# Dummy matmuls in five openings of an eight-core graph network kernel, and a reordering of its first layer

**Trace summary.** How to read it: one execution, slowest core, us unless ns; L and a number is a source line. 1 busy time by engine, 2 the same in 40 slices (tenths; PEclk the granted TensorE clock), 3 DMA queues, 4 the chain that set the end, 5 groups by cost and what they waited for, 6 DMA issues and landing times. The chain is left out here.

```text
span 482.5 us, 6345 instructions; the slowest of 8 cores (477.1 to 482.5 us)
## 1 busy us (share of the span) xinstructions
PE 412.9 (86%) x2152; PEld 311.6 (65%) x2154; DVE 372.0 (77%) x593; ACT 327.5 (68%) x514; POOL 247.1 (51%) x197
## 2 busy tenths in 40 slices
PE   4888879999949999999999999999898875893991
PEld 3645658768726787878787878788655664632650
DVE  6676978999867989999898989899647877636113
ACT  4368887996236888889888989889645841863231
POOL 4429978995816044666666565656626004361001
PEclk9997999999957999999999999999999995997896
DMA  6994200000000232111112122211200000000000
GB/s 153 289 171 99 43 2 0 1 0 1 2 0 0 23 23 23 18 21 15 22 16 24 22 24 22 23 22 25 23 1 0 1 0 1 2 0 0 1 0 22
DMA packets 14242, 13.68 MB, mean 28 GB/s; under 512 B 8642, under 2 KB 9858, under 8 KB 14210
## 3 DMA queue, kind: packets, MB, share of 16 engines
q1 hardware_dynamic: 11906, 6.99, 10.7%
q0 software_dynamic: 2304, 6.29, 5.9%
HBM read 15.08 MB, written 0.29 MB: 32 GB/s over the span
## 5 line engine op out<-in xcount | busy, mean ns | idle before, releaser
L1062 DVE TENSOR_TENSOR heads_PTl<-heads_T_ps,heads_PTh 128x512 fp32r<-128x512 f32 x128 | 83.6, 685 | 8.5 <-ACT heads_PTh L955 8.4
L1057 DVE CUSTOM_DVE_ANT_0 heads_neg<-heads_S_ps,program_mask 128x1024 f32<-128x1024 f32 x64 | 77.7, 1216 | 10.7 <-PE heads_S_ps L860 10.1
L964 ACT ACTIVATE heads_P<-heads_neg,heads_nmax 128x1024 f32<-128x1024 f32 x64 | 74.1, 1158 | 14.3 <-DVE heads_nmax L1057 11.8
L955 ACT ACTIVATE heads_PTh<-heads_T_ps 128x512 fp32r<-128x512 f32 x128 | 68.9, 589 | 13.5 <-PE heads_T_ps L872 13.3
L860 PE MATMUL heads_S_ps<-heads_x_cols,heads_y_st 128*128 128x512 f32 x256 | 72.6, 409 | 3.5 <-DVE heads_y_st L1020 2.6
L263 POOL TENSOR_TENSOR first_y<-first_y,first_e 128x1024 f32<-128x1024 f32 x29 | 69.7, 2428 | 6.5 <-ACT first_e L522 5.9
L872 PE MATMUL heads_T_ps<-program_ident,heads_P 128*128 128x128 f32 x512 | 68.4, 274 | 2.1 <-DVE heads_PTl L1062 2.0
L872 PEld LDWEIGHTS heads_T_ps<-program_ident,heads_P 128*128 128x128 f32 x512 | 59.4, 140 | 13.1 <-DVE heads_PTl L1062 5.0
L860 PEld LDWEIGHTS heads_S_ps<-heads_x_cols,heads_y_st 128*128 128x128 f32 x256 | 48.6, 194 | 19.4 <-DVE heads_y_st L1020 5.7
L883 PE MATMUL heads_O_ps<-heads_PTh,heads_x_rows 128*128 128x512 f32 x128 | 56.1, 438 | 1.9 <-DVE heads_att L1031 1.9
L1008 POOL TENSOR_TENSOR heads_cat<-heads_pos,heads_leak 128x512 f32<-128x512 f32 x14 | 18.0, 1288 | 65.6 <-ACT heads_leak L980 65.6
(11 more groups left out here) (359 smaller groups left out, 800.2 us busy)
## 6 DMA issues: line engine op xcount, KB each, us to landing
program_adjT<-in_adjT_dram POOLq DMA_DIRECT2D x8, 512.0 KB, 8.2
heads_rB<-row_dram SPq DMA_DIRECT2D x15, 256.0 KB, 6.1
program_mask<-in_adj_dram POOLq DMA_DIRECT2D x8, 256.0 KB, 17.4
program_wT<-in_WhT_dram SPq DMA_DIRECT2D x2, 256.0 KB
program_w_twice<-in_L_gnn_Wh_dram SPq DMA_DIRECT2D x2, 256.0 KB
program_x<-in_x_dram SPq DMA_DIRECT2D x1, 256.0 KB, 4.0
first_y<-in_HT_dram SPq DMA_DIRECT2D x1, 256.0 KB, 5.1
first_raw_h<-in_H_dram SPq DMA_DIRECT2D x1, 256.0 KB, 5.6
```

Source lines behind the costliest of these rows:

```text
L955: act.activation(PTh[n % 4][:, :], t_bank(t_item(n // 8, n % 8))[:, :], ACT.Copy).then_inc(pt_hi, 1)
L964: act.activation(P[c % 2][:, i % 4, :], neg[i % 2][:, :], ACT.Exp, bias=nmax[:, i % 2, :], scale=-1.0, accum_out=den[c % 2][:, i % 4:i % 4 ...
L1057: dve.tensor_tensor_reduce(neg[i % 2][:, :], S_ps[r % 2][:, :], k.mask[:, i, :], -1.0, 3.0e38, ALU.add, ALU.min, nmax[:, i % 2, :]).then_i ...
L1062: dve.tensor_tensor(PTl[n % 4][:, :], t_bank(t_item(n // 8, n % 8))[:, :], PTh[n % 4][:, :].bitcast(F32), ALU.subtract).then_inc(pt_lo, 1)
```

**Starting point.**

| | us |
|---|---|
| median of 3 runs | 482.92 (482.89 to 483.07) |
| profiled execution, its own time | 484.22 |
| its span on the slowest core | 482.5 |
| spans of the cores | 477.1 to 482.5 |
| TensorE busy | 412.9 (86%) |
| VectorE busy | 372.0 (77%) |
| ScalarE busy | 327.5 (68%) |
| GpSimd busy | 247.1 (51%) |

**Reference program.**

```python
h = x @ W
alpha = softmax(where(H.T > 0, leaky_relu(h @ a_node, 0.2), -1e9))
agg = einsum('ben,bnf->bef', alpha, h)
beta = sigmoid((h @ a_gn)[:, None, :] + (agg @ a_ge)[:, :, None])
all_he = elu(beta[..., None] * h[:, None] + (1 - beta[..., None]) * agg[:, :, None])
coefs1 = softmax(where(H > 0, attn_scores(elu(agg))[:, None, :], -1e9))
g = einsum('bne,benf->bnf', coefs1, all_he)
industry = (adj / deg) @ (x @ W_ind)
pair = stack([industry, g]); coefs2 = softmax(attn_scores(pair))
x = layernorm(x + sum_k coefs2[k] * pair[k])
# layer 2: 8 attention heads over adj and an output layer; layer 3: one attention with adj > 0.5
# layer 4: three steps of v = relu([v, adj @ v] @ W1.T + b1) @ W2.T + b2
```

**Modification.** A helper issues dummy matmuls of ones against ones (512 columns) that write PSUM banks not yet in use: 8 in the first layer's opening, 2, 3 and 3 in the heads', 4 and 1 in the threshold layer's, 3 in the causal layer's. In the first layer the mask is made by ScalarE behind its last exp. GpSimd joins pairs 11 and 30 too. The hidden rows are computed and copied before the hyperedge sums. The share is computed one place later, behind the last spread of coef, and the gate's half from `ti` behind the matmuls that feed `tg`. The copy of the share and the bias parts stand behind VectorE's last product, the wait for `ti` moves from TensorE's place 10 to the first turn, and the low part of coef is formed one place later.

```diff
--- before.py
+++ after.py
@@ -73,6 +73,12 @@
     k.retired = []
 
 
+def keep_busy(pe, bank, ones, count):
+
+    for _ in range(count):
+        pe.matmul(bank, ones[:, :], ones[:, :].unsqueeze(1).broadcast_to([128, 4, 128]), start=True, stop=True)
+
+
 def col(v):
     return v.rearrange("(p o) -> p o", o=1)
 
@@ -139,7 +145,7 @@
         fcW, fcb, av = attention[:, 0:128], attention[:, 128:129], attention[:, 129:130]
         a_node_b, a_gn_b, av_b = sb("a_node_b", [F, 128]), sb("a_gn_b", [F, 128]), sb("av_b", [128, 128])
         half_av = sb("half_av", [128, 2])
-        ones_raw, ones = sb("ones_raw", [128, 128]), sb("ones", [128, 128], F32R)
+        ones_raw, ones = sb("ones_raw", [128, 128]), k.ones
         raw_h, mask_ne = sb("raw_h", [128, NT, EDGES]), sb("mask_ne", [128, NT, EDGES])
         score, leaky, gn_score = (sb(n, [128, NT]) for n in ("score", "leaky", "gn_score"))
         rows = sb("rows", [128, NT, F + 1])
@@ -192,7 +198,7 @@
         norm = LayerNorm(nc, k, sb, sem, None)
         block = ctx.enter_context(nc.Block())
 
-        by_vector = [11, PAIRS - 2, PAIRS - 1]
+        by_vector = [PAIRS - 1]
         by_pool = [s for s in range(PAIRS) if s not in by_vector]
         FIRST_TURN = RING - 1
 
@@ -238,15 +244,15 @@
             pool.wait_ge(S["ident_step"], 1)
             pool.affine_select(out=k.ident[:, :], in_=k.ident[:, :], compare_op=ALU.is_equal, fill=0.0, base=0,
                                pattern=[[-1, 128]], channel_multiplier=1).then_inc(S["ident_step"], 1)
+            pool.memset(ones_raw[:, :], 1.0).then_inc(S["ones_set"], 1)
+            pool.wait_ge(S["ones_set"], 1)
+            pool.tensor_copy(ones[:, :], ones_raw[:, :]).then_inc(S["ones_set"], 1)
             pool.wait_ge(S["ident_step"], 2)
             pool.tensor_copy(ident2[:, :, :], k.ident[0:EDGES, 0:EDGES].unsqueeze(1).broadcast_to([EDGES, 2, EDGES])).then_inc(S["ident2_set"], 1)
             for w in (k.w1v[:, :], k.w1e[:, :, :], k.w2[:, :]):
                 pool.memset(w, 0.0).then_inc(S["zeroed"], 1)
             pool.memset(k.power[:, :], -0.5).then_inc(S["zeroed"], 1)
             pool.memset(k.square[:, :, :, F:F + 1], F * EPS).then_inc(S["zeroed"], 1)
-            pool.memset(ones_raw[:, :], 1.0).then_inc(S["ones_set"], 1)
-            pool.wait_ge(S["ones_set"], 1)
-            pool.tensor_copy(ones[:, :], ones_raw[:, :]).then_inc(S["ones_set"], 1)
 
             pool.wait_ge(S["h_in"], 16)
             for t in range(NT):
@@ -270,9 +276,6 @@
             pool.wait_ge(S["share_done"], 1)
             pool.tensor_tensor(straight[:, :, :], rows[:, :, 0:F], share[:, :].unsqueeze(2).broadcast_to([128, NT, F]),
                                ALU.mult).then_inc(S["straight_done"], 1)
-            pool.wait_ge(S["adj_in"], 16 * NT)
-            for t in range(NT):
-                pool.tensor_scalar(k.mask[:, t, :], k.mask[:, t, :], -MASKED, MASKED, ALU.mult, ALU.add)
             for q in range(2):
                 norm.roots(pool, q)
 
@@ -324,6 +327,8 @@
             pe.wait_ge(S["node_wide"], 1)
             pe.matmul(small_ps[:, 448:448 + F], a_node_b[:, :], WT, start=True, stop=True).then_inc(S["wa_f"], 1)
 
+            pe.wait_ge(S["ones_set"], 2)
+            keep_busy(pe, g_ps[:, 0:512], ones, 8)
             pe.wait_ge(S["ident_step"], 2)
             pe.wait_ge(S["leaky_done"], 1)
             for t in range(NT):
@@ -338,6 +343,8 @@
             pe.wait_ge(S["nmax_done"], 1)
             pe.transpose(small_ps[:, 0:EDGES], nmax[:, 0:1].broadcast_to([EDGES, 128]), k.ident[0:64, 0:64]).then_inc(S["nmaxT_f"], 1)
             rows_of(range(4, NT))
+            hidden_of(0)
+            hidden_of(1)
 
             pe.wait_ge(S["alpha_done"], 1)
             pe.wait_ge(S["gn_product"], 1)
@@ -357,7 +364,6 @@
 
             pe.wait_ge(S["aggT_sb"], 1)
             pe.matmul(small_ps[:, 136:137], aggT[0:F, :, :].rearrange("p a c -> p (a c)"), a_ge, start=True, stop=True).then_inc(S["q_f"], 1)
-            hidden_of(0)
             pe.wait_ge(S["attention_in"], 16)
             pe.wait_ge(S["q_done"], 1)
             pe.wait_ge(S["he_done"], 1)
@@ -365,7 +371,6 @@
             pe.wait_ge(S["tu_done"], 1)
             pe.wait_ge(S["av_wide"], 1)
             pe.matmul(small_ps[:, 384:384 + EDGES], av_b[:, :], tu[:, :], start=True, stop=True).then_inc(S["se_f"], 1)
-            hidden_of(1)
 
             pe.wait_ge(S["sel_done"], 4)
             pe.wait_ge(S["hT_sb"], 2)
@@ -422,6 +427,8 @@
                 if j >= 0:
                     for i in ([2 * j, 2 * j + 1] if j < 6 else [s - 5]):
                         if i < PAIRS - 1:
+                            if i == 0:
+                                pe.wait_ge(S["ti_done"], 2)
                             pe.wait_ge(S["part_done"], i + 1)
                             turn(i, 0)
                             turn(i, 1).then_inc(S["turned"], 1)
@@ -434,23 +441,18 @@
                     pe.wait_ge(S["indT_done"], 2)
                     for ch in HALVES:
                         pe.matmul(g_ps[:, ch], fcW[0:F, :], indT[:, ch], start=True, stop=True).then_inc(S["ui_f"], 1)
-                    pe.wait_ge(S["ti_done"], 2)
                 if 17 <= s < 17 + NT:
                     t = s - 17
                     pe.wait_ge(S["rest_done"], 1)
                     pe.wait_ge(S["both_set"], 2)
                     pe.matmul(g_ps[:, 128 * t:128 * t + F], rest[:, tile(t)], agg_both[:, :], start=False, stop=False,
                               skip_group_check=True)
-                if s == PAIRS:
+                if s == PAIRS + 2:
                     pe.wait_ge(S["part_done"], PAIRS - 4)
                     pe.wait_ge(S["kept_done"], 1)
                     for t in range(NT):
                         last = pe.matmul(share_ps[:, t:t + 1], kept[:, tile(t)], ones_raw[:, 0:1], start=True, stop=True)
                     last.then_inc(S["share_f"], 1)
-                if s == PAIRS + 1:
-                    pe.wait_ge(S["av_wide"], 3)
-                    for t in range(NT):
-                        pe.matmul(d_ps[:, t:t + 1], ti[:, tile(t)], half_av[:, 0:1], start=(t == 0), stop=False, skip_group_check=True)
 
             for n in range(2):
                 pe.wait_ge(S["part_done"], PAIRS + n)
@@ -466,6 +468,9 @@
             for n, ch in enumerate(HALVES):
                 pe.wait_ge(S["gT_done"], n + 1)
                 pe.matmul(ug_ps[:, ch], fcW[0:64, :], gT[:, ch], start=True, stop=True).then_inc(S["ug_f"], 1)
+            pe.wait_ge(S["av_wide"], 3)
+            for t in range(NT):
+                pe.matmul(d_ps[:, t:t + 1], ti[:, tile(t)], half_av[:, 0:1], start=(t == 0), stop=False, skip_group_check=True)
             for n in range(2):
                 pe.wait_ge(S["tg_done"], n + 1)
                 if n == 1:
@@ -495,6 +500,9 @@
                 if n == 0:
                     act.wait_ge(S["less_done"], 1)
                     act.activation(alphaT[:, :, :], alphaT[:, :, :], ACT.Exp).then_inc(S["alpha_done"], 1)
+            for n, ch in enumerate(HALVES):
+                act.wait_ge(S["hT_f"], n + 1)
+                act.activation(hT[:, ch], hT_ps[:, ch], ACT.Copy).then_inc(S["hT_sb"], 1)
             act.wait_ge(S["low_done"], 1)
             act.activation(elow[:, :], low[:, :], ACT.Exp).then_inc(S["elow_done"], 1)
             act.wait_ge(S["q_f"], 1)
@@ -508,9 +516,6 @@
             for n, ch in enumerate(HALVES):
                 act.wait_ge(S["beta_done"], n + 1)
                 act.activation(beta[0:64, ch], beta_whole[0:64, ch], ACT.Copy).then_inc(S["beta_hi"], 1)
-            for n, ch in enumerate(HALVES):
-                act.wait_ge(S["hT_f"], n + 1)
-                act.activation(hT[:, ch], hT_ps[:, ch], ACT.Copy).then_inc(S["hT_sb"], 1)
 
             for s in range(PAIRS):
                 ys, es = y[s % RING][:, :], e[s % 4][:, :]
@@ -542,6 +547,9 @@
                         act.activation(ti[:, ch], g_ps[:, ch], ACT.Tanh, bias=fcb).then_inc(S["ti_done"], 1)
                     if s == 12:
                         act.activation(agg_both[64 * n:64 * n + 64, :], agg2[:, 0, :], ACT.Copy).then_inc(S["both_set"], 1)
+            act.wait_ge(S["adj_in"], 16 * NT)
+            for t in range(NT):
+                act.activation(k.mask[:, t, :], k.mask[:, t, :], ACT.Copy, bias=MASKED, scale=-MASKED)
             for n, ch in enumerate(HALVES):
                 act.wait_ge(S["gT_f"], n + 1)
                 act.activation(gT[:, ch], gT_ps[:, ch], ACT.Copy).then_inc(S["gT_done"], 1)
@@ -666,7 +674,7 @@
                     dve.reduce_sum(weight[:, :], coef_rows[:, :, :], axis=AX_X).then_inc(S["weight_done"], 1)
                     dve.wait_ge(S["weight_done"], 1)
                     dve.reciprocal(rweight[:, :], weight[:, :]).then_inc(S["rweight_done"], 1)
-                if s == 3:
+                if s == 4:
                     dve.wait_ge(S["coef_hi"], 1)
```

(14 more changed lines are left out.)

**Estimate beforehand.** Serial chains over several engines bound the layers' openings and the first layer's end, nearly full TensorE, VectorE and GpSimd the pipeline between; -2 -1.5 -0.8 -1.7 -2 +0.6 = -7.4, less about 1 for overlaps: 476.5 us, range 473.0 to 480.5.

**After the run.** New time over old: 0.9848, so faster.

The changed kernel takes 476.02 us (median of 4 runs, 475.21 to 477.37), against 483.0 us (482.89 to 483.49) for the kernel before: ratio 0.9848, 95% interval 0.9827 to 0.9869. The forecast was 476.5 us.

A forecast was written before the change was run, and what follows sets the result against it.

The forecast's parts named there:

- The opening: First layer's opening: hidden rows earlier (about 2.5 us off the path, 4.1 us of matmuls inserted) plus a higher clock, net -2.
- the two terms for the layer's end: First layer's end: -0.8 for share and half gate behind the last spread, -1.7 for the mask's move less the half gate.
- The pipeline: First layer's pair pipeline: VectorE sheds two joins of about 1.2 us each, GpSimd gains two, TensorE stays full: -1.5.
- The last product: End of pipeline: VectorE's 1.68 us wait for a spread goes, but the fold then waits for the share: -0.8.
- The gate: Behind the last product: VectorE's four passes gain 2.7 us without GpSimd's mask, half gate takes back about one: -1.7.
- The later openings: Dummies raise the clock about 2 us earlier: heads -1, threshold layer -1; in the causal layer they delay ready work: +0.6.

**Why the time was right and half of its steps were not.**

The kernel became 7.0 us faster (ratio 0.9848), 6.5 were forecast. That the sum held was partly luck: the opening gave twice its term and two reorderings that had no term gave 1.6 us, while the two terms for the layer's end, 2.5 us together, came out at about nothing.

**Main cause.** Two things of similar weight. The reorderings in and behind the pair pipeline give 4.0 us by themselves: with every dummy left out the kernel took 478.88 us. Of that kernel's stretches, the one from the first y to that of pair 31 is 3.2 us shorter than before (about 1.0 from the wait for `ti`, 0.6 from the low part of coef, 0.6 from the join of pair 11 and 1.1 from fewer falls of the clock), the tail behind it 2.7 shorter, and the stretch from there to the heads 1.8 longer. The dummies give another 2.9 us, and about 2.2 of these come from the eight in the first opening (476.70 us with those alone). Those eight and the hidden rows' new place need each other: the first y started at 27.6 us before, at 25.7 with the eight dummies alone, at 27.5 with the reordering alone and at 23.2 with both. By the stretches of the median core the whole change gives 4.4 us up to the first y, 1.8 in the pipeline and 2.7 in its tail, loses 1.8 from there to the heads and gives 0.8 behind. The timeline of the opening says why its two parts need each other. Late and at the lower clock, the second half of the hidden rows ends the wait for the first spread. Early and at the lower clock, four matmuls take 3.62 us and delay the hyperedge sums by as much as they save. Early and at the higher clock they take 1.88 us.

**The opening (forecast -2, measured -4.4 up to the first y).** The mechanism was right and its size was off: the term weighed 4.1 us of inserted matmuls against 2.5 us saved and credited the clock with too little. Of the 4.4 us, 1.4 do not last: the stretch from the first y to the last y takes 83.6 us with all dummies and 82.2 us without any. The clock falls again in the opening, but a low clock in the pipeline's first few microseconds does no harm: core 1 has it from 17.4 to 27.6 us and still takes 82.1 us. What costs is mainly a second fall inside the pipeline, between 37 and 46 us, which six of the eight cores of the changed kernel have (82.6 to 86.2 us) and only two of the eight without dummies (84.7 us). Two stretches of the changed kernel from 39 to 46 us, core 1 and core 3 (the granted clock is the third column from the right):

```profile
39.00:46.00 7.00, 6.69 (x27) 4.42 (x25) 7.00 (x7) 5.69 (x7) 7.00 (x4) 1.00 0.51 113
...
39.00:46.00 7.00, 6.47 (x20) 4.94 (x21) 4.33 (x6) 4.08 (x5) 7.00 (x4) 0.53 0.43 87
```

The Trainium skill (TensorE: Matmul & The Clock Gate, What's actually happening) says that the throttled clock is the default and that activity releases it. The traces agree: the transposes behind the dummies took 1.03 us for eight, without dummies 1.89.

**The pipeline (forecast -1.5 for two joins).** The term was right: pair 11's join is worth 0.6 us where it stands and pair 30's 0.9 us in the tail. Giving both joins back cost 2.4 us in the whole time (478.43 us), as another 1.0 us came in the gate, whose matmuls met an earlier fall of the clock. What the forecast left out are two reorderings. The wait for `ti`, moved behind a spread that does not need it, gives 1.0 us: TensorE no longer idles 1.09 us ahead of that spread, and the stretch from the y of pair 10 to that of pair 12 falls from 8.3 to 7.3 us; this is read from the traces, no run moved the wait alone. The low part of coef, formed one place later, lets VectorE make the next y instead of idling 2.03 us; with it put back, in the kernel without dummies, the stretch to pair 4 went from 8.7 to 10.6 us and the time from 478.88 to 482.58 (ratios 0.9911 and 0.998). By pair 8 only 0.6 us of this is left at an unbroken clock, and no more is lost up to the last y; most of the rest of the difference lies behind the last product, under longer falls of the clock, and its cause is open. So 3.3 of the 4.0 us that the reorderings give were lost with this one place put back, and only 0.6 of them are explained.

**The last product (forecast -0.8 for the order on TensorE).** The forecast took the 1.68 us that VectorE waited for the last spread, less a wait of the fold for the share. The first part held: the tail from the last y to the end of the last product fell from 11.1 to 8.4 us, 1.8 of it by the order (with the joins given back it was 9.3); the rest, 0.9 us, is the join of pair 30 that VectorE no longer does. The second part was mis-sized: with the share (1.84 us on TensorE) behind the last spread the fold starts 2.45 us after the last product and not 0.9, which takes back 1.55 of the 1.8 us. No run put the share back, so this is read from the timelines alone.

**The gate (forecast -1.7).** This step failed. The stretch from the last product to the heads did not shrink but grew, from 15.4 to 17.2 us. The part on GpSimd held in its mechanism: VectorE's passes fell from 1.52 to 0.68 us once ScalarE made the mask, and with the mask on GpSimd again the stretch took 18.7 us. So the mask's move gives 1.5 us, not the 2.7 forecast (which the four passes before, of 1.05, 1.52, 1.41 and 1.52 us, do add up to; four times 1.52 less 0.69, the two times that the prediction names, would be 3.3). The Trainium skill (SBUF — State Buffer, SBUF: two separate sides) tells of a port pair that VectorE and GpSimd take in turns, whole instruction by whole instruction, and that a VectorE instruction with two SBUF inputs needs it. The rows agree: passes with two SBUF inputs took 1.5 us beside the mask, the reduction with one input 0.69. What was mis-sized is what then ends last. The half gate (1.95 us) stands in the chain from tanh to the gate, which ended last once VectorE was quick: VectorE waited 1.66 and 1.31 us for it. The forecast let it take back about 1 us. With the half gate alone back in its old place the stretch took 15.5 us, the tail 9.3, and the kernel 475.42 us (ratio 0.9843), within the noise of the changed one. So its move costs 1.7 us and saves 1.0. Together, the order on TensorE gained 1.8 us up to the last product and lost about 3.3 behind it, half of that by the half gate and half by the later fold. From the last y to the heads the whole change gives 1.0 us (26.5 to 25.5), about what the join of pair 30 gives.

**The later openings (forecast -1.4 in sum).** Leaving their dummies out took the kernel to 476.70 us, within the interval of the changed kernel; by the stretches the heads' opening is worth 0.6 us where 1 was forecast, the threshold layer nothing (40.5 us with and without) where 1 was forecast, and the causal layer loses 0.2 (38.3 us without, 38.5 with), less than the 0.6 forecast. Why the threshold layer gains nothing is open.

**What to carry to other kernels.**

Dummies and a reordering can be worth little apart and much together, so test them in both combinations. When matmuls are moved off one chain, look for the chain that ends last afterwards: here a 1.9 us group moved past the last spread cost more in the gate (1.7 us) than it had gained (1.0). Where an engine idles for a small copy, ask whether the next piece of its pipeline can stand in front, and measure at the pipeline's end: of 1.9 us gained at pair 4 here, 0.6 were left at pair 8. A wait in an engine's list belongs ahead of the first instruction that needs it, and no earlier.

**What the runs showed of the hardware that was not expected.**

The clock column does not tell all. Two stretches of the changed kernel, core 1 (PEclk is the third column from the right):

```profile
0.00:8.00 8.00, 4.48 (x14) 3.38 (x15) 5.34 (x11) 5.10 (x3) 2.01 (x14) 1.00 0.69 143
...
18.00:28.00 10.00, 7.05 (x19) 3.61 (x19) 8.01 (x16) 6.09 (x10) 0.00 (x0) 0.52 1.07 244
```

And a line of the kernel before from the timeline of its opening, core 1, in a stretch (0 to 12 us) where the column shows 1.00 as well:

```profile
7.66 1.89 PE L330 MATMUL first_coef_ps<-program_ident,first_leaky 128*64 128x128 f32 x8 [3.51 <-DVE first_leaky L582]
```

The same eight transposes took 1.03 us in the changed kernel at the end of its first stretch. In both traces the column shows full speed ahead of the first change on record, though the durations differ by nearly two; there the durations have to be asked. From 18 to 28 us it is 0.52, the level of 1.2 GHz, in which the first spreads run.

Identical programs on eight cores drift apart with the clock: the spans were 477.1 to 482.5 us before and 468.6 to 475.6 after. The first y starts at 23.2 to 23.7 us on seven cores and at 25.6 on core 3, where the clock had fallen by the time of the hidden rows; the slowest core sets the metric, and so part of a gain that the median core shows (479.1 to 471.5 us, 7.6) is not in the time.
